# Adjacency tiles of a graph attention layer loaded two row blocks per transfer

## The edit

Bodies 1 to 14 load their 8 tiles in four transfers, the last body its first four tiles in two; each of these 58 transfers reads 4 MB: the same column half of two neighbouring row blocks, into two neighbouring slots. It is issued when both slots have been read, and `edges` of either tile waits for one semaphore that counts the whole pair. Body 0 and the last four tiles of the last body keep a transfer per tile (the last tile its two halves), with semaphores of their own.

```diff
+    SINGLE = 4
...
-        s_adj = [sem(f"adj_loaded_{t}") for t in range(RT)]
+        s_first = [sem(f"adj_loaded_first_{t}") for t in range(RT)]
+        s_adj = [sem(f"adj_pair_loaded_{t}") for t in range(RT // 2)]
+        s_end = [sem(f"adj_loaded_last_{t}") for t in range(RT - SINGLE)]
...
         adj_v = adj.rearrange("(i k p b) j -> k b i p j", p=P, b=2, k=KE // 2)
+        adj_w = adj.rearrange("(i k p b) j -> k i p b j", p=P, b=2, k=KE // 2)
...
+                def load_pair(i, k):
+
+                    i, b, h = place(i, k)
+                    pool.dma_start(adj_ring[:, k:k + 2, :], adj_w[b // 2][i, :, :, h * UW:(h + 1) * UW])\
+                        .then_inc(s_adj[k // 2], 16)
...
                 for i in range(1, NI):
-                    for k in range(BU - 1 if i == NI - 1 else BU):
-                        pool.wait_ge(s_edge, (i - 1) * BU + k + 1)
-                        load(i, k)
+                    for k in range(0, SINGLE if i == NI - 1 else BU, 2):
+                        pool.wait_ge(s_edge, (i - 1) * BU + k + 2)
+                        load_pair(i, k)
+                for k in range(SINGLE, BU - 1):
+                    pool.wait_ge(s_edge, (NI - 2) * BU + k + 1)
+                    load(NI - 1, k, s_end[k - SINGLE])
...
                 def edges(i, k):
 
                     dve.wait_ge(s_T, i * BU + k + 1)
-                    dve.wait_ge(s_adj[k % RT], (i + k // RT) * 16 + 16)
+                    n = i + k // BU
+                    if isinstance(n, int) and n == 0:
+                        dve.wait_ge(s_first[k], 16)
+                    elif isinstance(n, int) and n == NI - 1 and k % BU >= SINGLE:
+                        dve.wait_ge(s_end[k % BU - SINGLE], 16)
+                    else:
+                        dve.wait_ge(s_adj[k % BU // 2], n * 16)
```

More of the change, by code:

```diff
@@ L442, in _, with load @@
                 nc.gpsimd.tensor_copy(spread_of[:, 2:4], ident[0:3, 1:3]).then_inc(s_const, 1)
-                def load(i, k):
+                def load(i, k, loaded):
                     i, b, h = place(i, k)
                     pool.dma_start(adj_ring[:, k % RT, :], adj_v[b // 2, b % 2][i, :, h * UW:(h + 1) * UW])\
-                        .then_inc(s_adj[k % RT], 16)
+                        .then_inc(loaded, 16)
+                def load_pair(i, k):
+                    i, b, h = place(i, k)
+                    pool.dma_start(adj_ring[:, k:k + 2, :], adj_w[b // 2][i, :, :, h * UW:(h + 1) * UW])\
+                        .then_inc(s_adj[k // 2], 16)
                 for b in range(NR):
@@ L457, in _ @@
                         .then_inc(s_xc, 1)
-                    load(0, b)
+                    load(0, b, s_first[b])
                 for k in range(NR, BU):
-                    load(0, k)
+                    load(0, k, s_first[k])
                 for i in range(1, NI):
-                    for k in range(BU - 1 if i == NI - 1 else BU):
-                        pool.wait_ge(s_edge, (i - 1) * BU + k + 1)
-                        load(i, k)
+                    for k in range(0, SINGLE if i == NI - 1 else BU, 2):
[4 more added lines that the diff above has]
+                    load(NI - 1, k, s_end[k - SINGLE])
                 pool.wait_ge(s_edge, (NI - 1) * BU)
                 _, b, h = place(NI - 1, BU - 1)
-                for n, loaded in enumerate((s_adj[RT - 1], z_half)):
+                for n, loaded in enumerate((s_end[BU - 1 - SINGLE], z_half)):
                     pool.dma_start(adj_ring[:, RT - 1, n * TW // 2:(n + 1) * TW // 2],
@@ L734, in last_edges @@
                     dve.wait_ge(s_T, NI * BU)
-                    for n, loaded, count, written in ((0, s_adj[k], NI * 16, z_edge), (1, z_half, 16, s_edge)):
+                    for n, loaded, count, written in ((0, s_end[k - SINGLE], 16, z_edge), (1, z_half, 16, s_edge)):
                         part = slice(n * UW // 2, (n + 1) * UW // 2)
```

## The program it belongs to

```python
def reference(x, adj, W, a):
    h = relu(layernorm(x))
    Wh = h @ W
    a1, a2 = a[:64, 0], a[64:, 0]
    e = leaky_relu((Wh @ a1)[:, None] + (Wh @ a2)[None, :], 0.2)
    attention = softmax(where(adj > 0, e, -9e15), axis=1)
    return x + elu(attention @ Wh)
```

## Baseline

| | |
|---|---|
| median of 3 executions | 671.5 us (671.31 to 671.65) |
| the profiled execution's own time | 671.83 us |
| its span, first to last instruction | 670.0 us |
| TensorE busy, share of the span | 635.0 us, 95% |
| ScalarE busy | 631.1 us, 94% |
| VectorE busy | 619.5 us, 92% |
| adj's DMA queue, share of 16 engines | 96.0% |
| chain that ended last, by engine | ScalarE 32%, DMA 28%, TensorE 20%, VectorE 11%, issue 7% |

### One profiled run, no edit

One profiled execution on the slowest core, in us unless ns is written; L12 is line 12 of the kernel. 1 busy time (PEld: TensorE's weight loads), 2 busy tenths in 40 slices (PEclk: granted clock), 3 DMA queues, 4 the chain that ended last, 5 costly groups with the idle time before them and its releaser, 6 DMA issues.

```text
span 670.0 us, 23442 instructions
## 1 busy us (share of the span) xinstructions
PE 635.0 (95%) x10422; PEld 622.4 (93%) x10422; DVE 619.5 (92%) x654; ACT 631.1 (94%) x372; POOL 82.7 (12%) x149
## 2 busy tenths in 40 slices
PE   4878999999999999999999999999899998989997
PEld 4758999999999999999999999999899998989997
DVE  5999999999999999889999999998989989898997
ACT  5799999899999999999999999999899998989982
POOL 7101201101111111000101101010110110101000
PEclk9988999999999999999999999999899999999999
DMA  9999999999999999999999999999999999999980
GB/s 211 217 214 217 215 216 217 217 217 217 218 215 217 217 216 216 218 215 217 216 217 217 216 216 215 218 216 216 217 218 217 215 216 218 215 217 217 216 182 21
DMA packets 32240, 141.05 MB, mean 211 GB/s; under 512 B 3664, under 2 KB 15696, under 8 KB 15952
## 3 DMA queue, kind: packets, MB, share of 16 engines
q0 software_dynamic: 18576, 134.23, 96.0%
q1 hardware_dynamic: 13168, 6.29, 4.2%
q10 hardware_dynamic: 464, 0.07, 0.1%
HBM read 272.70 MB, written 2.10 MB: 410 GB/s over the span
## 4 chain that ended last, share of the span: by engine, by line
ACT 32%; DMA 28%; PE 20%; DVE 11%; issue 7%; POOL 1%; ACTq 0%; DVEq 0%
DMA adj_ring<-in_adj 28%; ACT work L525 23%; ACT work L533 7%; DVE code L728 7%; PE psum L1070 6%; PE psum L1068 6%; PE psum L1048 3%; DVE code L746 1%; PE psum L1037 1%; PE psum L1015 1%; DVE work L752 1%; DMA work<-in_x 1%; PE psum L1005 1%; POOL work L455 1%; ACT last_steps L538 1%
## 5 line engine op out<-in xcount | busy, mean ns | idle before, releaser
L1068 PE MATMUL psum<-V,work 128*128 128x130 f16 x4096 | 492.8, 219 | 0.6 <-DVE work L752 0.5
L1070 PE MATMUL psum<-V,work 128*128 128x130 f16 x4096 | 493.1, 221 | 0.0
L525 ACT ACTIVATE work<-trow,Wh 128x4096 int8<-128x4096 f32 x128 | 477.6, 3735 | 0.0
L1068 PEld LDWEIGHTS psum<-V,work 128*128 128x128 fp8e4 x4096 | 402.2, 98 | 0.9 <-issue 0.9
L1070 PEld LDWEIGHTS psum<-V,work 128*128 128x128 fp8e4 x4096 | 397.8, 97 | 0.0
L728 DVE TENSOR_SCALAR code<-adj_ring 128x4096 uint8<-128x4096 bf16 x127 | 290.5, 2288 | 13.7 <-DMA adj_ring<-in_adj 13.7
L746 DVE SCALAR_TENSOR_TENSOR code<-work,code 128x1024 int32<-128x1024 int32 x128 | 156.6, 1223 | 13.3 <-ACT work L525 11.0
L1048 PE MATMUL psum<-identb,code 128*128 128x128 bf16 x2048 | 137.3, 221 | 17.1 <-DVE code L746 13.7
L533 ACT COPY work<-psum 128x1024 int32<-128x1024 int32 x128 | 130.7, 1024 | 16.0 <-PE psum L1048 15.6
L1048 PEld LDWEIGHTS psum<-identb,code 128*128 128x128 bf16 x2048 | 121.0, 99 | 22.0 <-DVE code L746 11.7
L448 POOL DMA_DIRECT2D adj_ring<-in_adj x127 | 72.3, 570 | 524.7 <-DVE code L728 517.0
(11 more groups left out here) (91 smaller groups left out, 153.7 us busy)
## 6 DMA issues: line engine op xcount, KB each, us to landing
adj_ring<-in_adj POOLq DMA_DIRECT2D x127, 1024.0 KB, 31.8
work<-in_x SPq DMA_DIRECT2D x4, 512.0 KB, 6.2
last_steps<-in_x SPq DMA_DIRECT2D x16, 128.0 KB, 13.9
out_y<-last_steps SPq DMA_DIRECT2D x15, 128.0 KB, 13.9
adj_ring<-in_adj POOLq DMA_DIRECT2D x2, 512.0 KB, 36.0
out_y<-last_steps SPq DMA_DIRECT2D x4, 32.0 KB, 1.5
early_sums<-in_L_gnn_W ACTq DMA_DIRECT2D x4, 16.0 KB, 5.3
a_sb<-in_L_gnn_a ACTq DMA_DIRECT2D x1, 0.5 KB, 4.1
```

What stands on the lines that cost most here:

```text
L525: nc.scalar.activation(sign[:, k % 2].bitcast(I8), trow[:, h * UW:(h + 1) * UW], ACT.Sign, bias=(Wh[:, B, 0:1] if isinstance(B, int) else ...
L1068: nc.tensor.matmul(sums_of[:, 0:FP], up8[:, j // 2, j % 2], V[:, jb, 0:FP], start=begins and j == 0, stop=False, skip_group_check=True)
L1070: last = nc.tensor.matmul(sums_of[:, FP:2 * FP], down8[:, j // 2, j % 2], V[:, jb, FP:2 * FP], start=False, stop=stops and j == HB - 1, sk ...
```

## A guess before measuring

The prediction took the DMA, moving 216 GB/s without pause, to set the end. 671.5 us plus 4.1 (5.1 late, less 0.58 + 0.44 of idle time won back) minus 0.4 for completion packets gave 675.2 us, range 670.0 to 677.2.

## Timing with the edit

New time over old: 1.0065, so slower.

With the change the kernel takes 675.96 us (median of 4 executions, 675.46 to 676.09) against 671.56 us before, measured beside it: a ratio of 1.0065, 95% interval 1.0047 to 1.0082. The profiled span grew by 4.2 us, from 670.0 to 674.2 us. The two profiled executions took 671.83 and 676.09 us, the former 0.3 us above its median, so tenths of a microsecond between two profiles can be scatter.

What follows compares the result with a forecast made beforehand.

Steps and rivals of the forecast that it cites:

- The DMA sets the end: Whole run: the DMA moves 216 GB/s without pause, so the load stream should end when it did, or slightly earlier.
- waits and later issue: Earlier bodies lose nothing; issuing a pair one tile later costs nothing, as a load waits 31.8 us for its turn.
- One pair's wait near the end costs a tile's time: Last body: edges of tile 2 wait for tile 3, landing at about 632.7 instead of starting at 627.64: 5.1 us late.
- VectorE wins back the 1.0 us: Last body: VectorE regains only 0.58 + 0.44 us idle; last edges come 4.1 us late, and the dependent steps after move along.
- 0.4 us off for 928 completion packets: Load queue: 58 fewer transfers with 16 completion packets each, 928 of 18576, guessed to take 0.4 us off.
- The strongest way to the other side: DMA engines: 0.14 us per completion packet, 58 per engine, give back 8.1 us, ending at 667.5; faster by over 0.2%: 0.19.

## Review

### Why the prediction was right in its time, and where a step missed

The main cause is the wait of one pair close to the end. After the change the edges of the last body's tile 2 wait until tile 3 has landed too, and start at 632.14 us instead of 627.64: 4.50 us late, of which 0.3 us are won back, so the span grows by 4.2 us (670.0 to 674.2) and the time from 671.56 to 675.96 us. The kernel before with that one pair alone took 676.85 us; the change with its last two bodies loaded tile by tile, and 52 pairs ahead of them, took 670.76 us, against 671.4 us for the kernel before, measured beside both. It is the wait and not the later issue of a pair: with each pair sent as two transfers under the same common wait, the kernel took 676.1 us, and its tile 2 had landed at 627.04 us and lay until tile 3 landed, at 632.11.

- **The DMA sets the end, and the change moves the same bytes at the same rate.** Right for the kernel before, whose last wait for a load, that of tile 6, lies 22 us ahead of the end. From 580 to 620 us the DMA wrote 216 GB/s before and 217 after. After the change the last wait for a load is that of tile 2, and from the fourth tile on TensorE sets the end. The pairs of the earlier bodies, whose waits and later issue the prediction held to be free, are free: see the 670.76 us above.
- **One pair's wait near the end costs a tile's time, 5.1 us by the spacing of the loads.** Right in mechanism, a little too large: tile 2 started 4.50 us late in the change and 4.93 us late with the single pair. The prediction placed the landing of tile 3 at 632.7 us, and in the kernel before it did land at 632.75; but after the change the pair landed 0.70 us sooner, at 632.05.
- **VectorE wins back the 1.0 us that it had idled behind tile 2, and all that follows its last edges moves as a whole.** This step missed. VectorE won back 1.19 us, and its last edges came only 3.31 us late, against 4.1 forecast; but the end came 4.2 us late, so what follows did not move with them. From the fourth tile of the last body TensorE works 4.63 us a tile back to back, before and after the change, and had 0.30 us of slack there, where it waited for tile 6; 0.30 us is what came back. The prediction read the slack on the engine that waits for the loads, and should have read it on the engine that is busy almost without a gap from there to the end.
- **0.4 us off for 928 completion packets, called a guess.** (They are 16 for each of the 58 transfers saved, and report that it has landed.) Not borne out. With each pair sent as two transfers of 2 MB, and all those packets back, the kernel took 676.1 us against 675.96 us, and the edges of tile 2 started 0.07 us later. The forecast of 675.2 us came so near partly by luck: its three terms were each off and partly cancelled. The forecast was 5.1 - 1.0 - 0.4, the profiles show 4.50 - 0.30.
- **The strongest way to the other side, 8.1 us given back because each completion packet would hold its DMA engine for 0.14 us,** is excluded by the same run: all 928 packets together changed the time by 0.14 us, within the scatter of the runs. In the trace of the kernel before such a packet took 0.017 us on average. The Trainium skill, "DMA: Bandwidth & Descriptors", section "Anatomy of one DMA — SWDGE (gpsimd) path", says that the write to the semaphore is itself nearly free and that a transfer's fixed time is mostly the wait for the receipt of its last write; the trace agrees with the first, by those 0.017 us, and no run here separates the second.

Nor does a larger transfer move data faster here. The Trainium skill's "DMA: Bandwidth & Descriptors", section "Bandwidth", gives 78% of the peak for a transfer of 1 MB and 97% for one of 16 MB. This case has only the step from 1 to 2 MB written per transfer, with several transfers queued, and its traces show no gain there: 216 GB/s with 1 MB, 217 GB/s with 2 MB.

How a late start is won back can be read off two runs. With the last body loaded tile by tile but pairs up to body 14, the last pair made its first tile start 3.98 us late, tile 2 of the last body still started 1.06 us late, and the kernel took 672.75 us. More than half of what was won back came at one place. Ahead of the last body's fourth tile VectorE first works out the sums of the body before, and TensorE waits: there its work on that tile began 6.52 us after that on the third in the kernel before, but 4.86 us in this one. With two bodies loaded tile by tile nothing of the late start was left. Four single tiles at the end, as in the change, leave 4.2 us of 4.50: the late tile 2 delays those sums as well, so TensorE waits there as long as in the kernel before (1.73 us in both), and behind that it has only 0.30 us of slack.

Open: the 0.6 us by which the kernel with 52 pairs beat the kernel before, and why the loads of that kernel and of the change land some 0.7 us sooner near the end. Completion packets are not shown to be the reason: the kernel with 52 pairs has 832 fewer, but putting 928 back in the change cost 0.14 us in time. A part can be scatter: the profiled execution of the kernel before took 671.83 us, 0.4 us above the median of 671.4, and the kernel with the single pair, whose loads are the same up to there, began the last body's first edges at their load's heels 0.23 us sooner than that profile (617.38 against 617.61). The kernel with 52 pairs also has two of VectorE's bodies unrolled. The rest was not isolated.

### What to carry to other kernels

Where a queue of loads is several transfers deep and the DMA never pauses, as here, joining loads is not shown to save time (0.14 us, within the scatter), and the price of the joint completion showed only where the consumers run at the heels of the loads and can't catch up before the end. Go back to small loads early enough for the busiest engine to win back one load's time: add up the idle time that this engine has between the last joined load and the end. Here that took more than one body of 8 tiles; four tiles were too few. Read that slack on the engine whose work runs without a gap to the end, not on the one that does the waiting. Other depths of the queue and other sizes were not tried.

### What was not expected of the hardware

In the kernel before with one pair alone, tiles 2 and 3 of the last body, TensorE waited 5.3 us for the codes of tile 2, and the granted clock of the next stretch, 636 to 640 us, was 0.50, the lower of its two levels (1.2 GHz instead of 2.4); 640 to 645 us still had 0.82. The first 16 transposes after the pause took 1.86 us instead of 1.05. The next transposes came 4.36 us after the edges of their tile began (639.10 to 643.46 us), against 3.70 us in the change (638.67 to 642.37 us), so about 0.66 us of that kernel's loss follow the fall of the clock. In the change itself the clock stayed at 1.00 from 615 to 650 us: there the edges of the tiles 0 and 1 had started 4.45 and 4.43 us late as well, so that TensorE still had work from them, and its longest wait in that stretch was 1.73 us.
